# Fetching one of 24 gathered chunks of source rows by 128 single-row DMAs from SyncE and ScalarE

**Profile.** One profiled execution on the slowest core, in us unless ns is written; L12 is line 12 of the kernel. 1 busy time (PEld: TensorE's weight loads), 2 busy tenths in 40 slices (PEclk: granted clock), 3 DMA queues, 4 the chain that ended last, 5 costly groups with the idle time before them and its releaser, 6 DMA issues. The chain is left out here.

```text
span 11385.2 us, 144952 instructions
## 1 busy us (share of the span) xinstructions
PE 6908.5 (61%) x52956; PEld 5313.3 (47%) x52956; DVE 6784.4 (60%) x8156; ACT 2830.3 (25%) x2654; POOL 6394.5 (56%) x6717
## 2 busy tenths in 40 slices
PE   9955555555555555699999998443443444344435
PEld 4433333333333333599989998333333333333334
DVE  5488888888888888522232223555555555555555
ACT  4333333333333333300000001112211221121112
POOL 4377777777777777100000000677777777777775
PEclk9967776767677776799999999666666666666667
DMA  9933333333333333599979997444444444444442
GB/s 384 396 119 131 131 128 127 128 127 127 128 127 131 132 129 128 181 370 370 370 275 371 369 370 262 120 106 106 110 107 106 106 111 106 106 108 110 106 106 71
DMA packets 480425, 2020.09 MB, mean 177 GB/s; under 512 B 193465, under 2 KB 246136, under 8 KB 354776
## 3 DMA queue, kind: packets, MB, share of 16 engines
q1 hardware_dynamic: 205304, 1283.59, 32.3%
q0 software_dynamic: 206272, 317.25, 11.7%
q10 hardware_dynamic: 68768, 418.23, 10.0%
HBM read 1385.92 MB, written 632.61 MB: 177 GB/s over the span
## 5 line engine op out<-in xcount | busy, mean ns | idle before, releaser
L1305 POOL DMA_INDIRECT big<-Pd,mt x3223 | 3048.4, 946 | 1165.0 <-issue 944.1
L433 POOL DMA_INDIRECT big<-Yd,ix x3223 | 3048.1, 946 | 1013.0 <-issue 982.3
L532 PE MATMUL ps<-ring 128*128 128x490 bf16 x3223 | 1411.6, 534 | 1771.1 <-DVE ring L470 1739.1
L467 DVE TENSOR_TENSOR ring<-ps,vw 128x2940 bf16<-128x2940 f32 (+1 forms) x516 | 1724.7, 3342 | 401.1 <-PE ps L534 401.1
L532 PEld LDWEIGHTS ps<-ring 128*128 128x128 bf16 x3223 | 410.6, 127 | 2564.0 <-DVE ring L470 1367.9
L1334 DVE TENSOR_TENSOR ps<-ps,big 128x1024 f32<-128x1024 f32 x403 | 481.7, 1226 | 1697.5 <-DMA big<-Pd,mt 1697.5
L1441 PE MATMUL ps<-idt,total 128*128 128x128 f32 x135 | 64.1, 474 | 2147.3 <-DVE total L1347 2147.3
L554 ACT ACTIVATE Z<-ps 128x1470 bf16<-128x1470 f32 (+1 forms) x584 | 797.6, 1400 | 1249.1 <-PE ps L534 1249.1
L554 ACT ACTIVATE big<-ps 128x1470 bf16<-128x1470 f32 (+1 forms) x576 | 785.9, 1399 | 1219.2 <-PE ps L534 1219.2
L671 PE MATMUL ps<-big,cb 128*128 128x192 bf16 x12642 | 1065.5, 246 | 0.0
L671 PEld LDWEIGHTS ps<-big,cb 128*128 128x128 bf16 x12642 | 1036.4, 98 | 11.5
(11 more groups left out here) (215 smaller groups left out, 11975.3 us busy)
## 6 DMA issues: line engine op xcount, KB each, us to landing
Yd<-big SPq DMA_DIRECT2D x196, 1024.0 KB, 8.8
Aj<-Z SPq DMA_DIRECT2D x65, 3062.5 KB, 9.9
big<-Aj SPq DMA_DIRECT2D x130, 1531.2 KB, 8.3
cb<-Aj ACTq DMA_DIRECT2D x130, 1531.2 KB, 8.4
Aj<-big SPq DMA_DIRECT2D x64, 3062.5 KB, 9.9
cb<-Aj SPq DMA_DIRECT2D x128, 1531.2 KB, 8.3
Z<-Aj ACTq DMA_DIRECT2D x128, 1531.2 KB, 8.5
dr<-in_dstr SPq DMA_DIRECT2D x135, 1152.0 KB, 7.4
```

The source lines that it names most:

```text
L433: e.indirect_dma_start(gv[j][:, k, 0:64], None, table, bass.IndirectOffsetOnAxis(ap=ix[j][:, k:k + 1], axis=0)).then_inc(sm[f"g{j}"], 16)
L467: nc.vector.tensor_tensor(one[r][:, 0:m, :], bc_t(iof, m, W * NT), bc_f(vw[j][:, k], m, W * NT), ALU.is_equal)
L532: nc.tensor.matmul(PS[q][:, 0:W * NT], olo[r][:, c, :], one[r][:, c, :], start=True, stop=False)
L1305: e.indirect_dma_start(gv[j][:, k, :], None, Pd, bass.IndirectOffsetOnAxis(ap=mt[j][:, k:k + 1], axis=0)).then_inc(sm[f"g{j}"], 16)
```

**Starting point.**

| what | value |
|---|---|
| time, median of three runs | 11380.04 us (11378.86 to 11381.55) |
| profiled execution, its own time | 11387.2 us |
| its span | 11385.2 us |
| wide pass, from the first gather to the start of the last | 7138.6 to 11259.3 us |
| busy from 7138 to 11261 us: POOL | 3048.37 us |
| the same: VectorE | 2396.56 us |
| the same: TensorE | 1683.60 us |
| the same: ScalarE | 822.37 us |
| granted TensorE clock there | 0.67 |

**Reference program.**

```
msg_in = concatenate([nodes[row], nodes[col], edge_features], axis=-1)   # row = source, col = target
messages = relu(msg_in @ mW1 + mb1) @ mW2 + mb2
aggregated = segment_sum(messages, col, num_segments=N)
```

**Patch.** POOL gathers 23 of the 24 chunks of a full block. The 24th comes by 128 DMAs of one row of `Pd` each, to one partition each. Their indices come in an extra array as one row of 128 numbers per block, loaded by SyncE into `srow`. ScalarE issues rows 0 to 47 after its `Qd` loads, SyncE rows 48 to 127 after its loads of the block; each reads eight indices at a time into registers. VectorE waits for the 23 gathers and the 128 rows (`r0`, `r1`) before its first step. The last block, which has fewer chunks, gathers with POOL as before.

```diff
+RK = K - 1
+RA = 48
...
+            srow = [s.enter_context(nc.sbuf_tensor(f"srow{j}", [1, P], I32))[:, :] for j in range(2)]
...
+            def rows(e, engine, j, lo, hi):
+                for p0 in range(lo, hi, 8):
+                    v = nc.values_load_multi_w_load_instructions(
+                        srow[j][0:1, p0:p0 + 8], engines=[engine], min_val=0, max_val=N - 1,
+                        skip_runtime_bounds_check_because="a source index names a row of the node table")[1]
+                    for p in range(8):
+                        e.dma_start(gv[j][p0 + p:p0 + p + 1, RK, :], Pd[bass.ds(v[p], 1), :]).then_inc(sm[f"r{j}"], 16)
...
+                def names(b, j):
+                    e.dma_start(srow[j], srcr[b]).then_inc(sm[f"s{j}"], 16)
...
# SyncE, turn(b, j, i)
-                        e.wait_ge(sm[f"g{j}"], 16 * K * i + 16 * K)
+                        e.wait_ge(sm["ar"], reg(e, b + 1))
+                        names(b + 2, j)
+                        e.wait_ge(sm[f"g{j}"], 16 * RK * i + 16 * RK)
                         e.wait_ge(sm["rel"], reg(e, b + 1))
                         indices(b + 2, j)
                         e.wait_ge(sm["x2"], reg(e, b + 2))
                         load(b + 2, j)
+                        e.wait_ge(sm[f"s{j}"], 16 * i + 32)
+                        e.sem_inc(sm["rs"], 1)
+                        rows(e, SP, j, RA, P)
...
# POOL, turn
-                    for k in range(KL if last else K):
+                    for k in range(KL if last else RK):
...
# VectorE, turn
-                    e.wait_ge(sm[f"g{j}"], 16 * K * i + 16 * (KL if last else K))
+                    e.wait_ge(sm[f"g{j}"], 16 * RK * i + 16 * (KL if last else RK))
+                    e.wait_ge(sm[f"r{j}"], 16 * P * i + 16 * P)
...
# ScalarE, end of turn(b, j, i)
                         load(b + 2, j)
+                        e.wait_ge(sm[f"s{j}"], 16 * i + 32)
+                        e.sem_inc(sm["ra"], 1)
+                        rows(e, AE, j, 0, RA)
+                        e.sem_inc(sm["ar"], 1)
```

More of the change, by code:

```diff
@@ L11 @@
 AX = mybir.AxisListType
+SP, AE = mybir.EngineType.SP, mybir.EngineType.Activation
 N = 12500
@@ L46, with build @@
 GRP = [(g * 4, min(4, NT - g * 4)) for g in range((NT + 3) // 4)]
+RK = K - 1
+RA = 48
 EPS = 1e-5
-def build(nc, x, xT, meta, metaA, dstp, d0, d0s, jrow, half, dstr, wgt, efT, base, basa, ident, iota, basis, compT, l0v, res_wT,
+def build(nc, x, xT, meta, metaA, dstp, d0, d0s, jrow, half, dstr, srcr, wgt, efT, base, basa, ident, iota, basis, compT, l0v, res_wT,
           W1, l1b1, W2, l1b2, mW1, mb1, mW2, mb2, uW1, ub1, uW2, ub2, out):
@@ L1281, in turn @@
                         load(b + 2, j)
+                        e.wait_ge(sm[f"s{j}"], 16 * i + 32)
+                        e.sem_inc(sm["rs"], 1)
+                        rows(e, SP, j, RA, P)
                 indices(0, 0)
+                names(0, 0)
+                names(1, 1)
                 load(0, 0)
                 indices(1, 1)
+                for j in range(2):
+                    e.wait_ge(sm[f"s{j}"], 16)
+                    rows(e, SP, j, RA, P)
                 e.wait_ge(sm["ot"], 1)
@@ L1288, in sync @@
                 short_blocks(e, turn, NB)
+                for j in range(2):
+                    e.wait_ge(sm[f"s{j}"], 16 * (NB // 2 + 1 - j))
+                    e.wait_ge(sm[f"r{j}"], 16 * P * (NB // 2 + 1 - j))
                 for j in range(2):
@@ L1637, in build @@
                "xb", "tv"], dense1b)
-        edge_phase(["m0", "m1", "f0", "f1", "dq", "w", "io", "ot", "oh", "rel", "pool", "ag", "tr", "sm", "acc"] + [
+        edge_phase(["m0", "m1", "f0", "f1", "s0", "s1", "r0", "r1", "ar", "rs", "ra", "dq", "w", "io", "ot", "oh", "rel", "pool", "ag", "tr", "sm", "acc"] + [
             f"{n}{q}" for n in ("p", "x", "hi", "y", "c", "o") for q in range(3)], wide, "g0", "g1", "si")
@@ L1681 @@
         "dstr": dst.transpose(0, 2, 1).reshape(NB + 2, 1, EB),
+        "srcr": src[:, :, K - 1].reshape(NB + 2, 1, P),
         "d0s": np.concatenate([np.repeat(d0[o:o + NCA].reshape(NA, KA), W, axis=1).T for o in range(2)], axis=1),
```

**Effect.** Change in run time: +18.0%.

The changed kernel takes 13429.51 us (median of 8 runs, 13427.51 to 13437.87) against 11380.3 us (11377.69 to 11383.5). The ratio is 1.1801, 95% interval 1.1789 to 1.1814: 18% slower. The direction was forecast, the size was not: 2,049 us were lost where 1,220 were expected, and the time lies above the range.

What follows compares the result with a forecast made beforehand. The prediction took SyncE's issuing as the bound: near 40 us a block against 30.8, 134 x (40 - 30.8) = about 1230 us more, or 12600 us, between 11212 and 13300 us.

Steps and rivals of the forecast that it cites:

- That issuing becomes the limit, and SyncE's side of it first: Full blocks: issuing single-row DMAs outlasts POOL's 29.6 us a block, and SyncE, near 40 us, sets the period.
- SyncE's period of near 40 us: SyncE, each full block: 80 rows at 0.39 us take 31 us, register reads 6 to 7 us, plus four loads.
- the costlier reads, one for each index: Register reads of row indices: one read per index instead of per eight would carry the time beyond 13000 us.
- The rest of SyncE's block: SyncE's four loads a block, which on top of rows and register reads bring it near 40 us.
- ScalarE at about 33 us, above POOL's pace: ScalarE, each block: 48 x 0.39 + 6 x 0.65 = 23 us more makes about 33 us, above POOL's 29.6.
- POOL's gain of 168 us: POOL: one gather of about 1.25 us fewer in each of 134 full blocks gives back 168 us.
- The way to the other side: SyncE and ScalarE: one-row issue at 0.25 us or less keeps both within 29.6 us; 11212 us; faster: chance 0.2.
- the 0.25 us of the condition: Row issue on SyncE and ScalarE: at most 0.25 us with its registers, required for the whole 168 us saving.

**Why the prediction had the right side and the wrong size.**

The main cause of the loss is the time that SyncE needs to issue its 80 single-row DMAs a block. In the changed kernel they take 41 us of a period of 45.6 us a block, in which SyncE waits for no other engine, against a period of 30.7 us before. With ScalarE's 48 rows left out and SyncE's kept, the kernel still took 13428.03 us; with SyncE's left out and ScalarE's kept, 12199.8 us; with none, 11161.08 us. The mean period rose by 14.8 us, which over the 133 periods is 1,970 us of the 2,049. Most of the rest, 54 us, lies before the first block's first step: there SyncE issues 160 rows for the first two blocks, in 82.90 us, before it loads the second block. Another 15 us lie in the last block.

**That issuing becomes the limit, and SyncE's side of it first: right.** VectorE's long wait for ScalarE, 10.89 us in one block of the trace, looks like a cause and is a consequence: it vanished with ScalarE's rows, and the time stayed.

**SyncE's period of near 40 us: too small, and this is the step that failed.** It measures 45.65 us, 5.65 us more, which over 134 blocks is 760 us. It was built of 80 x 0.39 us for rows and ten register reads of 0.65 us, 37.7 us. Measured, rows and reads make 41.1 us, with one more read of 0.8 us ahead of them. Three errors are in that, one of them in the other direction:
- A one-row DMA issues in 0.225 us and not in the 0.323 us of the 96-partition loads from which it was priced: 8 us less over 80 rows.
- Between a row's three instructions and the next row's lie pauses of 0.13 us that no duration shows: over 10 us more. The prediction added durations and left out the spacing.
- A read of eight indices takes 0.78 us, not 0.65: 1 us more. It was still one read for eight rows, so the costlier reads, one for each index, that were to carry the time beyond 13,000 us did not occur: the time came there by the pauses and the rest.

The rest of SyncE's block was put near 2 us. It measures 4.5 us, or 3.8 us without the register read already counted above: 3.0 us from the load of the index row to the first row, with three more loads and that read, and 0.2 or 2.8 us at the end, 1.5 us on average. The 2.8 us comes at the jump back of the loop. After the branch SyncE records nothing for 2.5 us, in the kernel before for 0.12 us, and with every row read from a fixed address for 0.22 us. The instruction queue moved 36 packets before and 767 now; with SyncE's rows alone 437, with ScalarE's alone 368, and with fixed addresses, where a pass of SyncE's loop has 195 recorded instructions and not 535, 42. So the longer loop bodies are fetched again in each of 66 passes, (437 - 36) / 66 = 6 packets of 8 KB for SyncE and (368 - 36) / 66 = 5 for ScalarE. The Trainium skill, "Advanced Engine Details and Errata", section "ISA Cache", has 32 KB there in two lines of 256 instructions. The trace agrees: what is fetched again each pass, 49 KB for SyncE, is more than that, and the body of fixed addresses is not fetched again.

**ScalarE at about 33 us, above POOL's pace: right in kind, low in size.** With SyncE's rows left out its period was 36.8 us, of which its 48 rows took 24.3 us and its other work 9.9 us; the rest went before the first row and after the last.

**POOL's gain of 168 us: too small.** Without any single rows the kernel took 227 us less than before, not 168. POOL and a loop of waits through VectorE and TensorE set the pace together: in the middle of a block POOL waits for TensorE's matmuls of that block, 129.3 us in all in the kernel before and 53.7 us with one gather fewer. These 16 matmuls took 3.44 us a block before, at a granted clock of 0.54 in the stretch looked at, and 2.75 us in the mean without the rows, when every second block had the upper clock level for most of them (0.88). The prediction had taken POOL as the only bound.

**The way to the other side, that with a cheaper issue both engines keep within 29.6 us and the whole gain is there: refuted in its second half.** With each row read from a fixed address, so that no index goes through a register, a row cost SyncE 0.302 us, 24.2 us for its 80; ScalarE's 48 took 14.7 us. That is not quite the 0.25 us of the condition, and SyncE, its wait for VectorE included, was through with a block in 30.3 to 31.0 us. But then it stood idle for 6 to 8 us, waiting for gathers, and the kernel still took 12334.35 us, 946 more than the 11388.07 before. The time from the start of a block's last gather to VectorE's first step grew from 2.5 to 11.0 us. With every second row at fixed addresses it was 3.3 us and the kernel took 11258.26 us, 126 less than the 11384.17 beside it. So 128 rows a block, issued this fast, have a second price behind the first, in the landing of POOL's own gathers. In the changed kernel the same step takes 8.2 us, hidden by SyncE's longer period: most parts of the last gather land after some 5 us, beside SyncE's loads for a later block, and the last part some 3 us after them.

The trace with fixed addresses shows what is late. Of a block's last gather 15 of the 16 parts have landed 2.5 us after its start, as in the kernel before. One part of each of the last six gathers is missing then, and these come singly, over 8.3 us. The rows' packets, SyncE's and ScalarE's together, run one at a time. Between them comes one 4 KB packet of the gathers every 1.64 us, which takes 1.24 us where the median is 0.24 us, while POOL starts a gather every 1.25 us. That is what one DMA engine would do that has all the rows and one part of every gather. It is read from the traces and was not tested by spreading the rows, and why that packet takes 1.24 us stays open. With SyncE's register-addressed rows alone no packet of a gather took over 1 us.

ScalarE's queue has 81728 - 68768 = 12,960 packets more for 6,480 rows, two a row, one of data and one of 4 bytes, so each row went whole. The Trainium skill, "DMA: Bandwidth & Descriptors", section "Why a DMA increments its semaphore by 16 and not by 1", says that a DMA from SyncE or ScalarE uses the largest number of engines, up to 16, that divides the slowest dimension of both its sides, and the lowest-numbered ones, that a contiguous row has to be split into an outer dimension to go over several, and that a DMA from POOL ends on all 16. The trace agrees with one engine for a row, by its one packet of data; that the rows share it is told by their packets, which run one at a time.

**What to carry to other kernels.**

- An engine's issuing side has a budget like any other: count DMAs per block and multiply them by the pitch, the time from one issue to the next, not by the duration of one. Here a register-addressed row cost 0.51 us of SyncE or ScalarE, 128 of them 66 us for a gather that costs POOL 1.25 us.
- Before work is moved off the busiest engine, price the empty case: one gather fewer was worth 227 us here, 1.7 us a block, so whatever took its place on a second engine had to keep that engine's whole block within 29 us, with all its jumps and reads.
- When an engine that does arithmetic also issues DMAs, look at what waits behind them; and when many small DMAs share the machine with gathers, look at the landing of the gathers, part by part, and not only at the issue.

**What the runs showed that was not expected.**

- Single-row DMAs issue faster than wide ones: 0.225 against 0.323 us. With fixed addresses the whole pitch was 0.302 us, with addresses from registers 0.512 us.
- After a loop's jump back SyncE recorded nothing for 0.12 us in the kernel before, for 0.22 us where the body held 160 rows at fixed addresses, and for 2.5 us where it held 160 register-addressed rows.
- 128 single-row DMAs a block at fixed addresses, 64 KB, held up the last gather by 8.4 us, through one of its 16 parts, while 64 a block added 0.7 us.
- TensorE's granted clock differed between the kernels at the same place of a block, and changed 16 matmuls from 3.44 to 2.2 us in every second block.
- A relu that starts 11 us late behind 48 DMAs on its own engine cost nothing while another engine was slower still.
